# Filling the spare PSUM bank with V after the values product instead of before it, in a fused decoder layer

**Trace summary.** One profiled execution on the slowest core, in us unless ns is written; L12 is line 12 of the kernel. 1 busy time (PEld: TensorE's weight loads), 2 busy tenths in 40 slices (PEclk: granted clock), 3 DMA queues, 4 the chain that ended last, 5 costly groups with the idle time before them and its releaser, 6 DMA issues.

```text
span 1302.0 us, 20342 instructions
## 1 busy us (share of the span) xinstructions
PE 1043.4 (80%) x6121; PEld 659.4 (51%) x6121; DVE 793.0 (61%) x2206; ACT 578.7 (44%) x1439; POOL 343.0 (26%) x374
## 2 busy tenths in 40 slices
PE   5395485674777989989569999999876599999994
PEld 2142242341445655566226666666644466666662
DVE  6726627538355777767347767676764356565665
ACT  5354345335335777777214445353434133333331
POOL 3220330221242011210136646464743100000001
PEclk9597597687786999999769999999987789999997
DMA  5000000000001000000022212122110000000001
GB/s 169 5 6 17 2 16 6 2 16 0 0 1 41 14 13 14 13 1 1 1 53 69 60 47 62 36 62 64 35 39 1 1 13 18 18 16 20 16 17 36
DMA packets 43287, 33.37 MB, mean 26 GB/s; under 512 B 11266, under 2 KB 34018, under 8 KB 43234
## 3 DMA queue, kind: packets, MB, share of 16 engines
q1 hardware_dynamic: 43234, 32.70, 9.6%
HBM read 14.85 MB, written 1.05 MB: 12 GB/s over the span
## 4 chain that ended last, share of the span: by engine, by line
PE 57%; issue 19%; DVE 14%; POOL 6%; ACT 4%; SPq 0%; POOLq 0%; DVEq 0%; DMA 0%; ACTq 0%
PE psum L1678 10%; PE psum L1670 9%; PE psum L1542 5%; PE psum L1363 3%; PE psum L1370 3%; PE psum L1486 3%; PE psum L1595 2%; PE psum L1631 2%; PE psum L1556 2%; PE psum L1611 2%; DVE area L1128 2%; PE psum L1467 2%; PE psum L1473 2%; DVE negmax L1061 2%; POOL rT L568 2%
## 5 line engine op out<-in xcount | busy, mean ns | idle before, releaser
L1264 DVE SCALAR_TENSOR_TENSOR ntok<-psum,gate,ntok 128x128 f32<-128x128 f32 x512 | 144.3, 345 | 96.2 <-PE psum L1678 89.6
L1678 PEld LDWEIGHTS psum<-we,area 128*128 128x128 f32 x1024 | 130.1, 192 | 59.5 <-issue 31.0
L893 ACT ACTIVATE area<-psum,b1s 128x512 f32<-128x512 f32 x128 | 88.0, 687 | 151.5 <-PE psum L1670 148.9
L1678 PE MATMUL psum<-we,area 128*128 128x128 f32 x1024 | 138.7, 282 | 0.0
L865 ACT ACTIVATE area<-psum,negmax 128x128 f32<-128x128 f32 (+1 forms) x256 | 104.0, 423 | 68.5 <-DVE negmax L1165 68.5
L1670 PE MATMUL psum<-area,we 128*128 128x512 f32 x256 | 127.7, 601 | 0.0
L666 POOL TENSOR_TENSOR area<-area,rinv 128x512 f32<-128x512 f32 x64 | 94.2, 1474 | 125.2 <-DVE rinv L1221 124.8
L1128 DVE SCALAR_TENSOR_TENSOR area<-psum,ccol,cs 128x512 f32<-128x512 f32 x128 | 90.0, 745 | 52.3 <-PE psum L1542 50.9
L1061 DVE TENSOR_REDUCE negmax<-psum 128x2 f32<-128x512 f32 x128 | 82.3, 686 | 40.1 <-PE psum L1473 40.0
L797 ACT ACTIVATE area<-psum,negmax 128x256 f32<-128x256 f32 x256 | 102.0, 511 | 3.0 <-DVE negmax L1061 3.0
L946 DVE BATCH_NORM_STATS2 st<-psum 128x6 f32<-128x128 f32 x144 | 31.8, 284 | 107.5 <-PE psum L1314 105.3
(11 more groups left out here) (215 smaller groups left out, 2007.6 us busy)
## 6 DMA issues: line engine op xcount, KB each, us to landing
area<-area SPq DMA_DIRECT2D x256, 64.0 KB, 2.0
we<-in_L_ffn_re_w SPq DMA_DIRECT2D x62, 64.0 KB, 1.8
area<-in_L_attn_W SPq DMA_DIRECT2D x8, 256.0 KB, 2.8
area<-in_mask_BxSxS_ik SPq DMA_DIRECT2D x8, 256.0 KB, 3.0
area<-in_x SPq DMA_DIRECT2D x4, 256.0 KB, 3.5
area<-in_ctx SPq DMA_DIRECT2D x8, 128.0 KB, 2.2
out<-ntok SPq DMA_DIRECT2D x4, 256.0 KB, 2.3
qkw<-in_L_ffn_q_w SPq DMA_DIRECT2D x1, 512.0 KB
```

Source lines behind the costliest of these rows:

```text
L893: act.activation(hE[:, g % 2, :], bank[g % 2], ACT.Gelu, bias=b1s[:, e2:e2 + 1]).then_inc(m_hg, 1)
L1264: last = nc.vector.scalar_tensor_tensor(res[:, n, :], bank[2 + g % 2][:, i * D:(i + 1) * D], gate[:, n, bass.ds(e, 1)], res[:, n, :], ALU. ...
L1678: last = nc.tensor.matmul(bank[2 + g % 2][:, i * D:(i + 1) * D], hE[:, g % 2, i * 128:(i + 1) * 128], we2[:, slot, :], start=True, stop=True)
```

**Starting point.**

| | before |
|---|---|
| median of 3 runs | 1303.83 us (1303.36 to 1305.44) |
| the profiled execution's own time | 1303.83 us |
| its span | 1302.0 us |
| PE busy | 1043.4 us (80%) |
| VectorE (DVE) busy | 793.0 us (61%) |
| ScalarE (ACT) busy | 578.7 us (44%) |
| GpSimd (POOL) busy | 343.0 us (26%) |
| PE busy from 740 to 800 us, granted clock | 56.59 us of 60, 1.00 |
| the v matmuls (L1549) | 128, in 32 fills of four, from 658.1 to 985.2 us |

**Reference program.**

```python
def _forward(x, ...):
    xn = _rmsnorm(x, gamma1)
    q = (xn @ q_w + q_b).reshape(b, s, H, HD).transpose(0, 2, 1, 3)
    k = (xn @ k_w + k_b).reshape(b, s, H, HD).transpose(0, 2, 1, 3)
    v = (xn @ v_w + v_b).reshape(b, s, H, HD).transpose(0, 2, 1, 3)
    q = _rope(q, theta)
    k = _rope(k, theta)
    scores = jnp.einsum('bhqd,bhkd->bhqk', q, k) * scale
    scores = jnp.where(causal, scores, -jnp.inf)
    attn = jax.nn.softmax(scores, axis=-1)
    ctx = jnp.einsum('bhqk,bhkd->bhqd', attn, v)
    ctx = ctx.transpose(0, 2, 1, 3).reshape(b, s, H * HD)
    attn_out = ctx @ o_w + o_b + xn
    an = _rmsnorm(attn_out, gamma2)
    # then a router, a shared expert and 31 routed experts on `an`
```

**Change tried.** In each step of the self-attention TensorE computes the v piece after `values(u - 2)`, ahead of the step's other spare fills (output projection and router steps), where it was computed before `values(u - 2)`. The order of fills in bank 7, the order of every other engine, the semaphores and their counts, and the amount of work stay the same. The fills in `SPARE_FIRST`, which run ahead of the first group, are not touched.

```diff
@@ -1643,13 +1643,10 @@
                         turn(u - 1)
                     if u < SU and (u + 2 < SU or following is not None):
                         self_scores(g, u + 2)
-                    for step in steps:
-                        if step[0] == "v":
-                            fill_spare(g, step, following)
                     if 2 <= u < SU + 2:
                         values(u - 2)
                     for step in steps:
-                        if step[0] not in ("half", "v"):
+                        if step[0] != "half":
                             fill_spare(g, step, following)
```

**Effect.** New time over old: 1.0125, so slower.

The changed kernel takes 1320.45 us (median of 5 runs, 1318.38 to 1323.55) against 1304.03 us (median of 5, 1303.36 to 1305.44): a ratio of 1.0125, 95% interval 1.0109 to 1.0140. It is 16.4 us slower. The profiled execution took 1318.47 us, with a span of 1316.7 us; before they were 1303.83 and 1302.0 us. In two later measurements with more runs the kernel before took 1304.54 and 1304.91 us. PE is busy for 1040.7 us, before 1043.4 us (the profile after holds 6091 of its matmuls, the one before 6121): the busy time did not grow, so the added time is idle time in the main.

A forecast was written before the change was run, and what follows sets the result against it. TensorE's order was taken as the limit where the change acts. Full groups at 12 us, plus the last group's 2.5 us less 0.5 us, gave +14 us, all on the path: 1318 us, between 1311 and 1324.

The forecast's parts named there:

- the wait that was forecast: Behind each moved v piece, TensorE idles for VectorE's whole read (0.69 us) and two signals before the next half: 0.78 us.
- The price of one piece: Each v piece with a half behind it costs 0.78 us less 0.20 to 0.27, some 0.5 to 0.6 us.
- Where the wait is exposed: In a full group seven of eight v pieces have a half behind them: 3 x 7 x 0.57 = 12 us.
- That the product gains nothing by going early: Product with V, moved ahead of the v piece: inputs long ready, result kept later, so no gain.
- The last group: Six v pieces: waits behind four or five cost 2.5 us; one long wait, 3.86 us, gives back about 0.5 us.
- The other side: Product filling the last group's long wait keeps full clock, other gaps largely absorbed: about 1300 us; faster had chance 0.03.
- A reading that was wrong: From 740 to 800 us, TensorE (busy 56.59 of 60 us) idles mostly before the half following a v piece.

**Why the prediction was right.**

The forecast was 1318 us, between 1311 and 1324, slower with a chance of 0.94; the kernel took 1320.45 us, and the wait that was forecast is what made most of it. Four groups of tokens pass through the self-attention; the first three, called the full groups, were forecast at 12 us of loss and lost 11.65 us, and the last was forecast at 2 us and lost 4.65 us.

**The main cause.** The V piece and the fill that follows it (mostly a half of the Q or K projection, below called a half) use one PSUM bank, and VectorE must have read the first before TensorE may write the second. Before the change the product with V stood between them and covered most of that read; after it, TensorE is idle for the read and its signals, 0.78 us (0.90 at three places) in place of 0.15 to 0.27 us. This makes 11.65 of the 16.4 us, in the three full groups. Three runs show it. With the V piece just as late but the transposes of the next step put ahead of the fill, so that TensorE has work during the read, the full groups fell from 242.95 back to 231.95 us (231.30 before the change); with that in the full groups alone, and the last group as it was, the whole kernel took 1304.30 us against 1304.91 us for the kernel before, a ratio of 0.9997 (0.9985 to 1.0009). In both runs VectorE reads the V piece as late in its order as in the changed kernel, so that lateness is not what costs the time. With the read cut from 0.692 to 0.425 us the wait went from 0.78 to 0.52 us.

The Trainium skill bears on why the fill may not start sooner: "PSUM — Partial Sum Buffer", in the section on bank collisions, says that TensorE's writes and another engine's reads must not meet in one bank and quadrant of partitions, and that semaphores should guard PSUM by bank and quadrant, in the simple version by bank. The traces show the wait which that guard costs; what happens without it was not tried here.

**The price of one piece.** It was forecast at 0.5 to 0.6 us: the gap of 0.78 us, read from the trace before at a place where a half followed a V piece directly, less the 0.20 or 0.27 us already paid. Over 21 pieces 11.65 us make 0.555 us, and the forecast for them was 12 us. That they agree so closely is in part luck. Read from the start of one half to the next, 19 of the 21 steps grew by 0.57 to 0.64 us, a little more than the 0.57 us of the sum; the other two grew by 0.29 and 0.30 us, and the end of each full group took 0.15 us less, some 1.0 us that the sum did not have. With only the first piece of each pair moved the full groups lost 6.42 us, 0.53 us each. That a gap could be priced from the old trace, since the new order already stood in it once, ahead of the first group, made the price good without a new run.

**Where the wait is exposed.** It was forecast that seven of eight pieces in a full group have a half behind them, and that the eighth, at the end of the group, is free, as a transpose follows. In the trace after, the row behind the eighth piece has no wait:

```profile
749.41 1.13 PE L1549 MATMUL psum<-vw,area 128*128 128x256 f32 x4
750.38 1.04 PE L1611 MATMUL psum<-ident,area 128*128 128x128 f32 x8
```

**That the product gains nothing by going early.** Its inputs were ready and its result is used later, it was said. This is nearly so. The waits behind V pieces in the full groups grew from 4.1 to 16.8 us, 12.7 us in all, and 11.65 us of that reached the time, though the product came up to 1.1 us earlier in its step. A little was gained: in the second and the third group the first V piece had waited 0.22 us for the read of the half before it, and the product now fills that wait. The matmuls don't trade places to fill the gap either. "PSUM — Partial Sum Buffer", in the section on engine and sequencer instructions, has the rule in the Trainium skill: matmuls start and complete in program order. The trace agrees: the transposes behind the waiting half at 709.05 us ran only after it, though they could have run in the 0.78 us, as they did once they were put ahead of it.

**The last group.** This term was mis-sized. It was forecast at 2 us, 2.5 us of waits less 0.5 us given back, and in the changed kernel it measured 4.65 us. The waits are what was forecast: read step by step from the two timelines, the fills behind V pieces cost 0.44, 0.63, 0.78 and 0.78 us more, and the step with the long wait gave back 0.20 us, in sum 2.43 us. The give-back was sized too large. The product left its place behind that V piece, where it took 1.06 us, for the wait ahead of it; but the router fill behind the V piece then waited 0.78 us for the read that the product had covered. The other 2.2 us are matmuls at TensorE's lower clock, which the sum had no term for. Between the same instructions of both timelines four stretches grew by 0.59, 0.48, 0.42 and 0.75 us with more of their matmuls at the longer durations; in the last of them, for one, 32 matmuls of the output projection took 4.90 us in place of 4.15. The granted clock shows it too (us of the stretch, PE busy, PEld, DVE, ACT, POOL busy, granted clock, DMA share, GB/s). The second stretch holds the same 60 matmuls before and after; the first begins with the product before the change and with the V piece after it, so its work is only nearly the same (81 and 71 matmuls). Before:

```profile
986.10:997.00 10.90, 9.07 (x81) 6.99 (x82) 4.74 (x14) 5.81 (x25) 1.83 (x2) 0.96 0.00 0
1008.60:1017.80 9.20, 9.20 (x60) 8.08 (x58) 1.38 (x2) 1.20 (x2) 0.00 (x0) 0.69 0.00 0
```

and after:

```profile
999.50:1011.80 12.30, 10.47 (x71) 7.92 (x70) 4.82 (x14) 5.88 (x25) 1.90 (x2) 0.83 0.00 0
1023.80:1033.70 9.90, 9.90 (x60) 8.85 (x60) 1.38 (x2) 1.20 (x2) 0.00 (x0) 0.63 0.00 0
```

Which matmuls meet the lower clock differs from kernel to kernel. With the change in the last group alone, that group lost 2.85 us, not 4.65; with the change in the full groups alone its untouched order took 103.90 us, 0.92 us less than before. So these 2.2 us go with where the clock fell and not with the waits behind V pieces. Each of these stretches is from one execution; whether the changed kernel always meets the lower clock there, and what sets the place, was not shown. The Trainium skill, "TensorE: Matmul & The Clock Gate", in the section on what is actually happening, has the levels as 1.2 and 2.4 GHz, set by how busy TensorE has been; the traces agree, with 2.08 us and 1.13 us for the same four matmuls, and TensorE idle for 3.86 us ahead of the slow ones. The length of the wait just ahead does not settle it alone: the same V piece took 2.07 us behind 3.28 us of waiting in the changed kernel, and 1.13 us behind 3.27 us with the change in the last group alone.

**The other side.** It was said that the product could fill the long wait of the last group and keep TensorE at full clock, with the other gaps absorbed. The wait shrank only from 3.86 to 3.28 us and the V piece behind it still ran at half clock, 2.07 us. Nor were the gaps absorbed: in the full groups TensorE's other waits hardly changed, and from 740 to 800 us PE was busy for 53.78 of 60 us, before the change for 56.59.

**A reading that was wrong.** It was said that TensorE's idle time from 740 to 800 us sits mostly before the half that follows a V piece. Of its 3.4 us of waits before the change, 1.0 us stands there; 1.0 us is for the read of a half, 0.7 us for that of an output projection and 0.7 us for ScalarE. The forecast did not use this share, only the single gaps.

**What to carry to other kernels.**

When several results take turns in one buffer, the order of the producer decides whether the consumer's read is hidden: behind each fill there should be work that doesn't need the buffer, at least as long as the read and its signals (here 0.78 us; four transposes of some 0.44 us left 0.35 us of the wait, eight left none). A move that leaves the work and every semaphore as they were can still cost that time at each step, and moving other independent work into the gap wins nearly all of it back (here 11.0 of 11.65 us). Look in the old trace for a place where the new order already stands; its gap is the price, less what is paid today.

**What the runs showed of the hardware.**

The wait of TensorE for a buffer followed the length of VectorE's read one for one: 0.692 us of read with a wait of 0.78, 0.425 us with 0.52, so about 0.09 us are left for the two signals together. Halving the columns of the read, 512 to 256 for each partition, took off 0.27 us, not half. If the rest goes with the columns, an estimate from these two sizes is that some 0.16 us of the read don't depend on them (0.425 less 0.267).

Where the lower clock fell was worth one to two us of this kernel without any change of order there: the untouched last group took 103.90, 104.34 and 104.82 us in three kernels, and the last group with late V pieces took 109.47 and 107.67 us in two. The full groups, at a granted clock of 1.00, took 231.30 and 231.28 us in two kernels with the same order, and 242.95 and 242.96 us in two others. A difference of a tenth of a per cent is therefore read better between two marks of the timeline, in a stretch at full clock, than from the total.
